# Small projections and the causal mask in two halves of the array's rows, biases in the copies, and another order of the sequence loop

**Profiler page.** One profiled execution on the slowest core, in us unless ns is written; L12 is line 12 of the kernel. 1 busy time (PEld: TensorE's weight loads), 2 busy tenths in 40 slices (PEclk: granted clock), 3 DMA queues, 4 the chain that ended last, 5 costly groups with the idle time before them and its releaser, 6 DMA issues. The chain is left out here.

```text
span 888.9 us, 29899 instructions
## 1 busy us (share of the span) xinstructions
PE 786.0 (88%) x9293; PEld 659.0 (74%) x9294; DVE 654.1 (74%) x1877; ACT 552.8 (62%) x1328; POOL 484.4 (54%) x672
## 2 busy tenths in 40 slices
PE   3799999999999999851359999999999999999995
PEld 2566666666666676640259989999899999999994
DVE  2358888888888888966968878889787766666663
ACT  1256666666666666643257877778778655555552
POOL 3335555555555555315637767767677745554443
PEclk9599999999999999975579999999999999999998
DMA  6304884111111110000002332322322333222332
GB/s 177 101 14 117 230 234 130 30 30 30 30 30 30 30 35 27 26 24 30 1 22 41 51 47 38 47 41 41 47 39 46 50 51 47 43 42 45 47 48 24
DMA packets 48932, 49.14 MB, mean 55 GB/s; under 512 B 14736, under 2 KB 43408, under 8 KB 48880
## 3 DMA queue, kind: packets, MB, share of 16 engines
q0 software_dynamic: 15680, 20.80, 15.1%
q1 hardware_dynamic: 33200, 27.69, 10.8%
HBM read 30.60 MB, written 17.86 MB: 55 GB/s over the span
## 5 line engine op out<-in xcount | busy, mean ns | idle before, releaser
L875 PE MATMUL bank<-region,gu_all 128*128 128x128 f16 x4686 | 277.6, 219 | 5.8 <-DVE region L1457 3.2
L875 PEld LDWEIGHTS bank<-region,gu_all 128*128 x4686 | 268.1, 97 | 13.3 <-issue 9.4
L627 POOL DMA_INDIRECT out_hidden<-region,row_idx x71 | 119.3, 1681 | 76.0 <-DVE region L1487 45.3
L899 PE MATMUL bank<-down_all,region 128*128 x1207 | 144.0, 273 | 3.5 <-DVE region L1469 2.6
L1457 DVE SCALAR_TENSOR_TENSOR region<-bank,tile_gain,region 128x384 f32<-128x384 f32 x142 | 86.5, 615 | 64.0 <-ACT region L1105 49.6
L899 PEld LDWEIGHTS bank<-down_all,region 128*128 128x128 f16 x1207 | 115.2, 98 | 17.1 <-issue 4.7
L1102 ACT ACTIVATE region<-bank,tile_gain 128x384 f32<-128x384 f32 (+1 forms) x142 | 74.6, 525 | 79.5 <-PE bank L875 75.4
L947 ACT ACTIVATE region<-bank,region 128x128 f32<-128x128 f32 x256 | 73.2, 369 | 58.1 <-DVE region L1184 58.1
L1184 DVE TENSOR_REDUCE region<-bank 128x4 f32<-128x512 f32 x128 | 82.4, 685 | 35.7 <-PE bank L707 35.6
L616 POOL DMA_INDIRECT region<-normed_tokens,tok_idx x71 | 71.1, 1001 | 59.2 <-DVE tok_idx L1482 18.9
L717 PE MATMUL bank<-ident,region 128*128 128x128 f32 x512 | 75.8, 283 | 23.9 <-ACT region L947 23.9
(11 more groups left out here) (226 smaller groups left out, 1449.7 us busy)
## 6 DMA issues: line engine op xcount, KB each, us to landing
gu_all<-in_gate_up SPq DMA_DIRECT2D x16, 352.0 KB
normed_tokens<-x_row SPq DMA_DIRECT2D x32, 129.0 KB, 2.4
gu_all<-in_gate_up SPq DMA_DIRECT2D x16, 256.0 KB
down_all<-in_down SPq DMA_DIRECT2D x8, 512.0 KB
out_hidden<-hidden SPq DMA_DIRECT2D x32, 128.0 KB, 2.3
region<-normed_tokens,tok_idx POOLq DMA_INDIRECT x71, 2.9
out_hidden<-region,row_idx POOLq DMA_INDIRECT x71
region<-in_emb,gathered_idx POOLq DMA_INDIRECT x64, 2.6
```

The lines of the kernel that those rows point to most:

```text
L627: eng.indirect_dma_start(out=out, out_offset=bass.IndirectOffsetOnAxis(ap=row_idx[:, at.u:at.u + 1], axis=0), in_=y_s[:, at.u, :], in_offs ...
L875: mm = eng.matmul(out, parts[c][w_part], xe_t[:, at.u, (x_part * KC + c) * P:(x_part * KC + c + 1) * P], start=(c == 0 and x_part + w_part ...
L899: mm = eng.matmul(bank[6][:, 0:D], h_part[:, half, c * P:(c + 1) * P], parts[c][w_part], start=(half == 0 and c == 0 and h_part is h_hi an ...
```

**Starting point.**

- median of 3 runs: 888.34 us (886.4 to 891.56)
- the profiled execution: 890.64 us, its span 888.9 us
- PE busy: 786.0 us (88%)
- DVE busy: 654.1 us (74%)
- ACT busy: 552.8 us (62%)
- POOL busy: 484.4 us (54%)
- the chain that ended last: PE 30%, of it L875 19% and L899 10%

**Reference program.**

```
h = 0.5 * (weight[h1] @ proj + weight[h2] @ proj)            # rank 64 -> 256
y = layernorm(layernorm(h)) * ln_w + ln_b
q, k, v = y @ wq, y @ wk, y @ wv                             # 16 heads of 16
attn = softmax(q @ k.T / 4 + causal) @ v
h = h + layernorm(h) + attn @ wo
x = layernorm(h); top-2 of softmax(x @ router.T)
h = h + sum over the two experts of w * down(silu(gate(x)) * up(x))
```

**Change tried.** Queries, keys and values no longer have a row of ones: the layer norm's bias goes through the weights once in the setup, that of queries and keys is added where ACT and DVE copy them out of the banks, and that of the values is multiplied with `wo` and added to the row that is kept for the residual. `z` is written twice side by side, so that its transpose holds the same 64 rows twice. The matmuls then use rows 0 to 63 for queries and the first half of the values, and rows 64 to 127 for keys and the second half. The mask is added by four 64x64 matmuls for two banks instead of two of 128x128.

The order inside `step` changes on all engines. PE before: scores of quarters 0 and 1; second half of the values' weighing; output; transposes of probabilities 0; of `z` and of the embedding; of probabilities 1; of the attention rows; scores 2 and 3; queries and keys; logits; transpose of `attn`; first half of the weighing; values; projection; transposes of probabilities 2 and 3. PE after: scores 0 and 1; values; transposes 2 of the sequence before; output; transposes 3; of the embedding and of `z`; scores 2 and 3; both halves of the weighing; queries and keys; transposes 0; of the attention rows; transposes 1; projection; transpose of `attn`; logits.

The setup is called inside the first steps, after the first embedding's projection, and waits only there for the attention's weights. The one-hots are made one pair at a time, in f16, with the token's number multiplied in by DVE; ACT and POOL no longer take part. The first expert's preparation is spread otherwise over the last steps, and its last piece comes after the first fetches.

```diff
...
+        causal = sb("causal", [P, 2, QH * P], BF16)
...
-        zqk_s = sb("zqk_s", [ZN, 2 * D])
-        zv_s = sb("zv_s", [ZN, D])
+        zqk_s = sb("zqk_s", [P, D])
+        zv_s = sb("zv_s", [P, P])
...
+        VALUES = [FB[:, D:D + P], VB[:, D:D + P]]
...
+            for r in range(2):
+                eng.wait_ge(const_q, 4 + r)
+                rows = causal[r * HP:(r + 1) * HP, 1, :]
+                eng.affine_select(out=rows, in_=rows, compare_op=ALU.is_ge, fill=NEG, base=(1 - r) * HP,
+                                  pattern=[[0, QH], [-1, P]], channel_multiplier=1).then_inc(const_q, 1)
+            eng.wait_ge(const_q, 6)
...
-                    eng.tensor_copy(base[:, mid.u, :], new_base[:, :]).then_inc(base_sb, 1)
+                    eng.tensor_tensor(base[:, mid.u, :], new_base[:, :], value_row[:, :], ALU.add).then_inc(base_sb, 1)
...
-            def weigh(g, u):
-                waits_apart(eng, (hashed, 5), (oh_hi, g + 1), (tab_mm, g - 1))
-                hi = onehot_hi[:, u, 0:GROUP * TILES].rearrange("p (c t) -> p c t", c=GROUP)
-                hv = onehot_hv[:, u, 0:2 * GROUP * TILES].rearrange("p (c v t) -> p c v t", c=GROUP, v=2)
-                eng.tensor_tensor(hv[:, :, 1, :], hi,
-                                  iota_pair[:, bass.ds(g * GROUP, GROUP)].unsqueeze(2).to_broadcast([P, GROUP, TILES]),
-                                  ALU.mult).then_inc(oh_hc, 1)
-
-            weigh(0, 0)
-            weigh(1, 1)
-            with eng.Fori(1, PAIRS // GROUP // 2) as k:
...
+                        for c in range(KC):
+                            mm = eng.matmul(PT[0][q * ROWS:(q + 1) * ROWS, n:n + 1], wqk_s[:, c, first:first + ROWS], lnb_s[:, c:c + 1],
+                                            start=(c == 0), stop=(c == KC - 1), skip_group_check=True)
+                for n in range(KC):
+                    for c in range(KC):
+                        mm = eng.matmul(PT[0][:, 2 * KC + n:2 * KC + n + 1], wv_s[:, c, n * P:(n + 1) * P], lnb_s[:, c:c + 1],
+                                        start=(c == 0), stop=(c == KC - 1), skip_group_check=True)
+                mm.then_inc(bias_ps, 1)
+                eng.wait_ge(r_flat, 2)
+                for n in range(KC + 1):
...
+                mm.then_inc(row_const, 1)
+                eng.wait_ge(fold_sb, 4)
 
             def scores(at, two):
 
                 if two == 0:
                     eng.wait_ge(k_sb, at.i + 1)
-                wait(eng, exp_sb, 2 * at.i + two)
-                wait(eng, dif_sb, 2 * at.i + two)
-                for q in (2 * two, 2 * two + 1):
-                    eng.matmul(S[q % 2][:, :], identb[:, :], causal[:, :], start=True, stop=False, skip_group_check=True)
+                    eng.wait_ge(q_sb, at.i + 1)
+                waits_apart(eng, (const_q, 7), (exp_sb, 2 * at.i + two), (dif_sb, 2 * at.i + two))
+                for c in range(2):
+                    for r in range(2):
+                        rows, half = slice(r * HP, (r + 1) * HP), slice(c * HP, (c + 1) * HP)
+                        eng.matmul(S[r][half, :], identb[rows, rows], causal[rows, r ^ c, :], start=True, stop=False,
+                                   skip_group_check=True)
...
             def step(ahead, early, front, mid, back, chosen, past, tail):
                 if mid is not None:
                     scores(mid, 0)
...
+                if mid is not None:
+                    if front is not None:
+                        eng.wait_ge(f_bn, front.i + 1)
+                    wait(eng, sum_sb, mid.i + 1)
+                    if tail == 4:
+                        eng.wait_ge(ones_rd, 2)
+                    wait(eng, v_sb, mid.i)
+                    for r in range(2):
+                        rows = slice(r * HP, (r + 1) * HP)
+                        mm = eng.matmul(VALUES[r], y_t[rows, :], zv_s[rows, :], start=True, stop=True)
...
                 if mid is not None:
-                    probs_turn(mid, 1)
+                    scores(mid, 1)
+                if back is not None:
...
+                    if early is not None:
+                        eng.wait_ge(embT_sb, early.i + 1)
+                    eng.wait_ge(sum_sb, front.i + 1)
+                    for m in range(KC):
+                        for r in range(2):
+                            rows, out_bank = slice(r * HP, (r + 1) * HP), (FB[:, 0:D], VB[:, D:2 * D])[r]
+                            mm = eng.matmul(out_bank[:, m * P:(m + 1) * P], zqk_s[rows, m * P:(m + 1) * P], y_t[rows, :],
+                                            start=True, stop=True)
+                    mm.then_inc(qk_ps, 1)
+                if mid is not None:
+                    probs_turn(mid, 0)
                 if back is not None:
                     eng.wait_ge(av_sb, back.i + 1)
...
-            def fill(k, u, first=False, last=False):
-                g = 2 * k + u
-                eng.wait_ge(oh_lo, g + 1)
-                eng.wait_ge(oh_hp, g + 1)
-                eng.wait_ge(oh_hc, g + 1)
-                for c in range(GROUP):
-                    mm = eng.matmul(bank[2][:, 0:2 * TILES], onehot_lo[:, u, c * P:(c + 1) * P],
-                                    onehot_hv[:, u, c * 2 * TILES:(c + 1) * 2 * TILES],
-                                    start=(first and c == 0), stop=(last and c == GROUP - 1))
+            for c in range(PAIRS):
+                eng.wait_ge(oh_lo, c + 1)
+                eng.wait_ge(oh_hi, c + 1)
+                mm = eng.matmul(bank[4][:, (c % 2) * TILES:(c % 2 + 1) * TILES], onehot_lo[:, c % RING, :], onehot_hi[:, c % RING, 0:TILES],
+                                start=(c == 0), stop=(c == PAIRS - 1), skip_group_check=True)
                 mm.then_inc(tab_mm, 1)
...
+                eng.wait_ge(ld_att, N_ATT)
+                eng.wait_ge(p_turned, 1)
+                for c in range(KC):
+                    eng.activation(centred_t[:, c], AV[:, c * RANK:(c + 1) * RANK].unsqueeze(1).to_broadcast([P, 2, RANK]), ACT.Identity,
+                                   scale=lnw_s[:, c:c + 1]).then_inc(p_scaled, 1)
...
+                for r in range(2):
+                    rows = slice(r * HP, (r + 1) * HP)
+                    eng.copy(zv_s[rows, :], OB[rows, r * P:(r + 1) * P]).then_inc(fold_sb, 1)
+                eng.wait_ge(row_const, 1)
+                eng.copy(value_row[:, :], S[1][:, 0:WIDE]).then_inc(row_in, 1)
 
...
-                    eng.copy(v_one[:, mid.u, :].rearrange("p (h x) -> p h x", x=ROWS)[:, :, 0:HD],
-                             VB[:, 0:D].rearrange("p (h e) -> p h e", e=HD)).then_inc(v_sb, 1)
+                    for r in range(2):
+                        act = eng.copy(v_one[:, mid.u, :].rearrange("p (h x) -> p h x", x=ROWS)[:, r * HEADS // 2:(r + 1) * HEADS // 2, 0:HD],
+                                       VALUES[r].rearrange("p (h e) -> p h e", e=HD))
+                    act.then_inc(v_sb, 1)
+                if mid is not None:
+                    exps(mid, 0)
                 if past is not None:
...
+                        act = eng.activation(q_t[:, front.u, m, :], FB[:, m * P:(m + 1) * P], ACT.Identity, bias=bias_s[:, m:m + 1])
+                    act.then_inc(q_sb, 1)
+                if mid is not None:
+                    exps(mid, 2)
                 if mid is not None:
...
+            def setup():
+                eng.wait_ge(r_mean_ps, 1)
+                eng.tensor_tensor(centred_r, rw_s[:, :, 0:EXPERTS], PT[0][:, 0:EXPERTS].unsqueeze(1).to_broadcast([P, KC, EXPERTS]),
+                                  ALU.add).then_inc(r_centred, 1)
+                eng.wait_ge(bias_ps, 1)
+                eng.tensor_copy(bias_s[:, :], PT[0][:, 0:3 * KC]).then_inc(bias_sb, 1)
+                eng.wait_ge(bias_sb, 1)
+                eng.tensor_copy(value_bias, bias_s[:, 2 * KC:].unsqueeze(2).to_broadcast([P, KC, P])).then_inc(value_b, 1)
+                eng.wait_ge(r_fold, 1)
+                eng.tensor_copy(wo_s[:, :, D:], PT[1][:, 0:KC * EXPERTS].rearrange("p (c n) -> p c n", c=KC)).then_inc(r_put, 1)
+                eng.tensor_copy(proj_r[:, :], PT[1][:, KC * EXPERTS:(KC + 1) * EXPERTS]).then_inc(r_put, 1)
 
...
 
-                eng.wait_ge(q_sb, front.i + 1)
+                eng.wait_ge(qk_ps, front.i + 1)
                 wait(eng, s_ps, 4 * front.i - 4)
-                eng.tensor_tensor(k_masked[:, front.u, :].rearrange("p (m a t) -> p m a t", m=KC, a=2),
-                                  FB[:, 2 * P:4 * P].rearrange("p (m t) -> p m t", m=KC).unsqueeze(2).to_broadcast([P, KC, 2, P]),
-                                  parity[:, :].unsqueeze(1).unsqueeze(3).to_broadcast([P, KC, 2, P]), ALU.mult).then_inc(k_sb, 1)
-
-            h = VB[:, D:2 * D]
+                for m in range(KC):
+                    key = eng.scalar_tensor_tensor(
+                        out=k_masked[:, front.u, m * 2 * P:(m + 1) * 2 * P].rearrange("p (a t) -> p a t", a=2),
```

(175 more changed lines are left out.)

407 lines of the change are left out of this document (167 added, 240 removed).

**Outcome.** Change in run time: -4.7%.

| | before | after |
|---|---|---|
| median | 887.86 us (4 runs, 886.4 to 891.56) | 846.88 us (4 runs, 843.71 to 848.44) |
| ratio | | 0.9528, 95% interval 0.9487 to 0.9568 |
| the profiled execution | 890.64 us, span 888.9 | 843.71 us, span 841.6 |

The change makes the kernel 41.0 us faster by the medians. The two profiled executions lie 47.3 us apart in span, since the one of after is the fastest of its four and the one of before lies above its median.

The account below looks back on a forecast made before the run. TensorE was taken to bound the sequence loop. 27 us from the loop, 4 from one-hots, 2 from conversions, 3 from setup and 3 from the loop's end made 39 us, so 849 us, range 826 to 876 us.

Parts of the forecast that it names:

- TensorE as the limit of the loop: Sequence loop: TensorE is the limit, busy 143.02 of 150 us; one step lasts 10.87 us.
- VectorE as a near limit: Sequence loop: VectorE, already 8.9 us of a step, gets about 0.15 us more; 0.85 of 1.1 us counted as gained.
- The sizes on TensorE: Loop step: queries and keys save about 0.45 us, values about 0.25, mask 0.4; 1.1 us of 10.87.
- The order of the step: Loop step: the new order may add or take a little; no size counted in the sum.
- The table: Between the stages: one-hots as 128 short f16 instructions at 0.14 us, 18 us, save 4 us; conversions behind them some 2 us.
- The end of the loop: End of the sequence loop: the other order there gives about 3 us.
- the setup: Setup behind the first projection: gives about 3 us.
- The experts' stage: Experts' stage: keeps its time.
- the loop: Sequence loop: 0.85 us gained per step, 32 times, 27 us.

**Why the prediction was right, point by point.**

**The main cause.** The forecast was 849 us from a shorter step of the sequence loop, where TensorE is the limit; 846.88 us was measured, 41.0 us less than before. Most of it is shown to be the matmuls side by side: with queries, keys, values and mask made one after another again, and all else left as changed, the kernel took 875.81 us, so running them side by side is worth 28.9 us. The steady steps, at full granted clock in every profile, say nearly the same: 0.83 of the 1.27 us that a step lost, 32 times 26.5 us. With only queries, keys and values put back in the same rows the kernel took 869.69 us, 0.51 us more per step. The remaining 13.7 us (before was 889.47 us in that comparison) are the new order, the setup and the table together.

**TensorE as the limit of the loop: right.** It was busy for 188.95 of 198.68 us of 18 steps and is busy for 171.72 of 175.90 us. The prediction feared VectorE as a near limit and cut the gain of a step from 1.1 to 0.85 us for it. VectorE did not become fuller: its busy time in 18 steps went from 162.25 to 154.00 us, 9.0 to 8.6 us a step, and did not rise by the forecast 0.15 us. ScalarE's rose by 0.1 us a step instead of 0.3. Some of the cut is there all the same. The projections side by side hold TensorE for 0.66 us less, and the step fell by only 0.51: the groups ahead of the embedding's projection and of the second mask hold it 0.07 and 0.08 us longer (0.44 to 0.50, 0.20 to 0.29 us). What they wait for no row names.

**The sizes on TensorE.** Queries and keys were to save 0.45 us of a step and the values 0.25. Against the same 64-row matmuls issued in the same rows they save 0.44 and 0.22 us (1.08 to 0.65 and 0.64 to 0.42). Against the kernel before, with its 65-row matmuls, it is 0.35 and 0.11 us (means of 18 steps, from 0.995 and 0.536), because the 64-row form, one after another, takes about 0.1 us longer than the 65-row one. The mask was to save 0.4 us; its own time fell by 0.37 us, from 1.05 to 0.68, but the two groups ahead of the masks each hold the engine 0.1 us longer. In the old kernel that left 0.13 us of a step (about 4 us in all, within the spread of the runs), and with the mask alone in quarters it took 888.51 us against 889.47, a ratio of 0.9989 (0.9969 to 1.001). In the new order, where TensorE is idle ahead of the masks anyway, the two groups grew by only 0.05 us together, and the quarters took 0.31 us off a step. The Trainium skill, "TensorEngine Tiling (Array Packing)", Key Properties, says that changing the tiling mode drains the engine; the trace agrees, with about 0.10 us per entry in the old order (0.43 to 0.53 us for the group ahead). The same section says that tiles execute in parallel and independently; the trace agrees: queries and keys took 1.08 us in the same rows and 0.65 us in two halves, and still 0.65 us with the issue order changed from alternating to queries first.

**The order of the step: undersized.** The prediction counted nothing for it ("may add or take a little"); this is the term that it had wrong in the loop, 0.44 us of a step. The steady step fell by 1.27 us. Of that, 0.83 us is side by side (10.60 to 9.77 us) and 0.44 us the rest. That rest is a balance: the 64-row projections, one after another, cost 0.19 us more than the old ones (1.08 and 0.64 us against 0.995 and 0.536), and against it stands the group of the output projection: from 1.70 us (mean of 18 steps, a wait of 0.47 to 0.60 us for ScalarE's exponentials in it) to 0.89 us. The weighing in one piece saves another 0.14 us, and the logits, which now stand ahead of a mask, take 0.26 us more from start to start (0.14 to 0.40), part of it idle. The output projection's group stays at 0.89 us when nothing is side by side, so it is the order that removed it: after the change the transposes behind the projection belong to the sequence before, whose exponentials are long done. Before, they were of the sequence whose scores had been made just ahead. That this placement alone would do it, with the rest of the old order, was not tried.

**The table: wrong in sign.** 4 us from the one-hots and 2 us of conversions were to go. The one-hots take 23.75 us instead of 20.94: 128 instructions at 0.185 us from start to start, where I had estimated 0.14 without a row for it. The conversions behind them did fall by 2 us (4.20 to 2.25 us from the last one-hot to the first token index), so the first token index comes 0.9 us later. The first expert matmul comes another 1.3 us later, against the events ahead of it. There one short conversion of VectorE takes 1.76 instead of 0.18 us, before and after:

```profile
451.22 0.18 DVE L1443 CAST exp_of<-region 1x71 int32<-1x71 f32 x1
```

```profile
404.20 1.76 DVE L1505 CAST exp_of<-region 1x71 int32<-1x71 f32 x1
404.26 1.65 POOL L552 TENSOR_TENSOR down_all<-scaled,down_all 128x768 f32 x1
```

Beside it GpSimd works on the piece of the first expert's weights that the change moved behind the first fetches. All four profiles of kernels with the new table show the same 1.76 and 1.65 us, started 0.06 us apart; no run moves the piece away, so that it is the cause is likely and not shown. That ACT and POOL are freed brings nothing visible: VectorE issued its one-hots without a gap before and after.

**The end of the loop: about right in sum, in two parts that differ.** 3 us were forecast, 7.1 us measured between the last output projection and the expert counts. More than half of it is GpSimd's queue. Before, two pieces of the first expert's weights stood ahead of the last choice of experts:

```profile
410.02 0.17 DVE L1352 TENSOR_TENSOR chosen_mask<-iota_expert,place_of 128x16 f32<-128x16 f32 x1
...
411.37 1.64 POOL L541 TENSOR_TENSOR down_all<-scaled,down_all 128x768 f32 x1
412.96 1.82 POOL L541 TENSOR_TENSOR gu_all<-scaled,gu_all 128x768 f32 x1
414.75 0.20 POOL L552 TENSOR_TENSOR both_h<-chosen_mask 128x8 bf16<-128x8 f32 x1
...
415.33 0.40 PE L826 MATMUL bank<-both_h,before 128*128 128x256 bf16 x1 [11.77 <-POOL cum_h L555]
```

After, nothing stands between:

```profile
366.84 0.17 DVE L1431 TENSOR_TENSOR chosen_mask<-iota_expert,place_of 128x16 f32<-128x16 f32 x1
...
367.16 0.20 POOL L563 TENSOR_TENSOR both_h<-chosen_mask 128x8 bf16<-128x8 f32 x1 [1.51 <-DVE chosen_mask L1431]
...
367.75 0.39 PE L857 MATMUL bank<-both_h,before 128*128 128x256 bf16 x1 [4.26 <-POOL cum_h L566]
```

From the choice to the count matmul it was 5.3 us and is 0.9 us, 4.4 of the 7.1 us. But some of the work only moved. In the last eight steps GpSimd now has five pieces of the first expert's weights (7.7 us) where it had none, and ScalarE has 7.5 us more to do; these steps gained 4.2 us where eight steady ones would have gained 10.1. Both stretches together gained 11.3 us, about 1 us more than eight steady steps. How much the added work cost these steps is open: they also hold fewer of the projections and masks, and no run separates the two.

**The start and the experts.** 3 us were forecast for the setup. The first scores come 1.7 us earlier (31.68 to 29.98 us), the first output projection 7.5 us. About half of the way between the two is at the lower granted clock, where a matmul group takes nearly twice as long (queries and keys before: 2.04 us at 26.72 us, 1.16 us in the steady steps), and a saving counts for as much more. That clock also rose earlier in this execution (0.63 from 36 to 44 us and 1.00 from 44 to 52, against 0.50 and 0.80 before); how long it lasts differs between runs, so the number is no property of the setup. The experts' stage gains 1.8 us, forecast 0. The sum of 39 us came close to 41.0 with terms off in both directions, and that closeness is luck: the table was forecast 8 us too well (6 gained against 2 lost), and the loop (27 against 32.9) and the start were forecast too small. What was right by reasoning is the core: TensorE limits the loop, and halves of its rows work side by side.

**What to carry to other kernels.**

Where TensorE is the limit, matmuls with at most 64 rows in two halves of the array save half of their instructions' time, and queries and keys did so in either order of issue. But an entry straight behind full-array work cost about 0.1 us here, and only 0.02 to 0.03 us where the engine was idle ahead of it anyway: pack long groups, few of them, and price them in the order in which they will stand. Look at what the in-order queue puts right behind the producer: transposes that need the last scores' exponentials belong a group or two later. At the end of a stage, nothing that is not needed yet should stand in a queue ahead of the last small link of the chain; look, too, at what the moved work does to the steps that now hold it.

**What the runs showed of the hardware that was not expected.**

The granted clock of TensorE is at its lower level (1.2 GHz, 0.50 in the rows) from before 36 us in all of these kernels, and rises at different times. After:

```profile
36.00:44.00 8.00, 8.00 (x47) 5.64 (x44) 4.45 (x10) 3.32 (x12) 3.47 (x5) 0.63 0.05 9
44.00:52.00 8.00, 7.63 (x90) 5.60 (x87) 5.69 (x15) 6.32 (x20) 2.92 (x6) 1.00 0.05 11
```

With queries first, then keys:

```profile
36.00:44.00 8.00, 7.69 (x38) 5.20 (x37) 3.83 (x9) 4.37 (x15) 2.48 (x4) 0.50 0.04 9
44.00:52.00 8.00, 8.00 (x42) 5.11 (x42) 2.81 (x9) 3.27 (x11) 3.72 (x7) 0.50 0.03 6
```

TensorE is as busy in both, and the step of the loop later on is the same 9.77 us, but from 44 to 52 us it ran 90 matmul instructions in one and 42 in the other. This kernel's first output projection came 6.4 us later (59.57 instead of 53.21 us), and its runs spread over 844.91 to 853.44 us. The Trainium skill, "TensorE: Matmul & The Clock Gate", Part 1, says that the count of matmuls at the low clock varies from run to run of one kernel; the difference between these two profiles agrees with it, and no profile here shows one kernel twice. The mean granted clock of single runs does vary for one kernel: with queries first it was 0.943 in two runs (852.47 and 853.44 us) and 0.951 and 0.952 in two (847.73 and 844.91 us). A difference of some microseconds between kernels like these is therefore better read from the steady steps than from the total.
